# Experts of one batch and capped attention of the next in one block

## The diff under test

The experts' stage of batch b and the projection, norm and capped attention of batch b+1 become one block. Each is written as generators that yield a place on a common scale, and each engine's program takes its next instructions from the generator that stands lowest on it. The order is fixed when the program is built; all waits on semaphores stay.

Each side now has four PSUM banks. The attention takes a head in nine segments of four blocks, with one bank for each of two score buffers, and issues the product with the values three segments behind the scores. The experts have one bank each for the gate and the up product and two for the down products, which are added to X after every step; the high part of a hidden value is made on DVE and not on ACT. The first batch's attention runs alone ahead of the loop, the loop makes three rounds, and the last batch's experts run alone after it, so that the code of a batch stands twice in the program.

To make room, the ternary weights and the split weights of the third layer are made in the setup, stored in DRAM and loaded again in every batch. The next batch's X is loaded half by half as each half of the output has been stored.

```diff
+def blend(*programs):
+    ahead = []
+    for i, p in enumerate(programs):
+        s = next(p, None)
+        if s is not None:
+            ahead.append([s, i, p])
+    while ahead:
+        turn = min(ahead, key=lambda x: (x[0], x[1]))
+        yield turn[0]
+        s = next(turn[2], None)
+        if s is None:
+            ahead.remove(turn)
+        else:
+            turn[0] = max(turn[0], s)
+def weave(*programs):
+    for _ in blend(*programs):
+        pass
...
+class CappedAttention:
+    D, NH, K0, ROWS, GW, NG, NSL, NPB, LAG = 16, 16, 256, 96, 32, 4, 2, 5, 3
+    def __init__(self, nc, c, core, name, norm, QK, V, SVT, Y, consts, banks, when):
+        S = lambda n: core.sem(f"{name}_{n}")
+        self.nc, self.norm, self.QK, self.V, self.SVT, self.Y, self.when = nc, norm, QK, V, SVT, Y, when
+        self.ident, self.identf, self.negk = consts
+        self.place = tile_places(self.NG)
+        self.SEG = segments(SEG0, self.NG, self.place)
+        self.NS = len(self.SEG)
+        sb = lambda n, shape, dt=F32: c.enter_context(sbuf(nc, f"{name}_{n}", shape, dt))
...
+        self.Pb = [sb(f"P{i}", [P, SEG0 * P]) for i in range(self.NPB)]
+        self.Tb = [sb(f"T{i}", [P, SEG0 * P]) for i in range(2)]
+        self.Sp = banks[0:2]
+        self.TP = banks[2][:, :].bitcast(BF16)
+        self.TO = banks[2][:, 0:self.NSL * P]
+        self.O = banks[3]
...
+        def scores(n, s):
+            g = n * NS + s
+            if s == 0:
+                pe.wait_ge(self.untangled, self.turns.index(("q", n)) + 1)
+                if n == 0:
+                    pe.wait_ge(self.zeroed, 2)
+            if g >= 2:
+                pe.wait_ge(self.tanh_done, g - 1)
+            seg, a = self.SEG[s], 0
+            while a < len(seg):
+                kb, qb = seg[a]
+                w = 1
+                while a + w < len(seg) and (a + w) % 4 and seg[a + w] == (kb, qb + w):
+                    w += 1
+                dst = self.Sp[g % 2][:, a * P:(a + w) * P]
+                last = nc.tensor.matmul(dst, self.KT[:, n // 4 % 2, kb * P:(kb + 1) * P],
+                                        self.QT[:, n % 2, qb * P:(qb + w) * P], start=True, stop=qb != kb,
+                                        skip_group_check=True)
+                if qb == kb:
+                    last = nc.tensor.matmul(dst[:, 0:P], self.ident[:, :], self.negk[:, :], start=False, stop=True,
+                                            skip_group_check=True)
+                a += w
+            last.then_inc(self.s_ready, 1)
+        def weigh(n, s):
+            g = n * NS + s
+            pe.wait_ge(self.exp_done, g + 1)
+            if s == 0:
+                pe.wait_ge(self.v_set, n // 4 + 1)
+                if n:
+                    pe.wait_ge(self.o_taken, n)
+                else:
+                    pe.wait_ge(self.norm.vtaken, 1)
+            done = set()
+            for x, (kb, qb) in enumerate(self.SEG[s]):
+                sl, gr = self.place[qb]
+                last = nc.tensor.matmul(self.O[gr * self.GW:(gr + 1) * self.GW, sl * P:(sl + 1) * P],
+                                        self.Vh[:, n // 4 % 2, kb, :], self.Pb[g % self.NPB][:, x * P:(x + 1) * P],
+                                        start=(s == 0 and gr not in done), stop=True, skip_group_check=True)
+                done.add(gr)
+            last.then_inc(self.pv_done, 1)
...
+        for n in range(NH + 1):
+            after = self.split(n + 1) if n + 1 < NH else []
+            for s in range(NS):
+                yield self.seg(n, s)
+                if n < NH:
+                    scores(n, s)
+                if s == 1 and len(after) == 2:
+                    turn(*after[0])
+                if s == 3 and after:
+                    turn(*after[-1])
+                if s >= self.LAG and n < NH:
+                    weigh(n, s - self.LAG)
+                if s < self.LAG and n:
+                    weigh(n - 1, NS - self.LAG + s)
+                if s == 6 and n:
+                    if after:
+                        pe.wait_ge(self.untangled, after[-1][1] + 1)
+                    turn_out(n - 1)
+                    if n == NH:
+                        break
+    def scalar(self, act):
+        nc = self.nc
+        total = self.NH * self.NS
+        for g in range(total + 1):
+            yield self.when(g)
+            if g < total:
+                act.wait_ge(self.s_ready, g + 1)
+                if g >= 2:
+                    act.wait_ge(self.exp_done, g - 1)
+                nc.scalar.activation(self.Tb[g % 2][:, :], self.Sp[g % 2][:, 0:SEG0 * P], ACT.Tanh,
+                                     scale=0.25 / 50.0).then_inc(self.tanh_done, 1)
+            if g:
+                h = g - 1
+                act.wait_ge(self.tanh_done, h + 1)
+                if h >= self.NPB:
+                    act.wait_ge(self.pv_done, h - self.NPB + 1)
+                nc.scalar.activation(self.Pb[h % self.NPB][:, :], self.Tb[h % 2][:, :], ACT.Exp,
+                                     scale=50.0).then_inc(self.exp_done, 1)
...
+    def tensor(self, pe):
+        yield from blend(self.project.tensor(pe), self.norm.tensor(pe), self.attention.tensor(pe))
...
+                moe = Experts(nc, c, core, "h3", ring, X, XT, identf, both("wr"), W["idx"][:, :], eps,
+                              scratch["gates"], given, next_x, stamps((0.0, 0.0), (0.22, 38.0), (1.0, 228.0),
+                                                                       (1.2, 300.0)))
+                ahead = Front(nc, c, core, "next", raw, low, (xt_sent, 16), both("w0qkv"), Y0,
+                              (ident, identf, negk), e50, ROPE[0], lambda s: s)
+                with nc.Block() as block:
+                    @block.sync
+                    def _(sp):
+                        weave(moe.sync(sp))
+                    @block.tensor
+                    def _(pe):
+                        weave(moe.tensor(pe), ahead.tensor(pe))
...
+TERN = {"w0f1": [P, KC, FF], "w0f2": [P, NF, C]}
-SCRATCH = {"wup": [P, KC, UPW], "wdn": [P, NCK, C]}
+SCRATCH = {"wup": [P, KC, UPW], "wdn": [P, NCK, C], "w2": [P, KC, 3 * C], "wa": [P, KC, 3 * C]}
...
+class Experts:
...
+        self.order = []
+        for k in range(len(self.steps)):
+            for n in range(self.upto[k - 1] if k else 0, self.upto[k]):
+                self.order += [("g", n), ("u", n)]
+            if k:
+                self.order += [("d", k - 1, i) for i in range(self.HT)]
+        self.order += [("d", len(self.steps) - 1, i) for i in range(self.HT)]
+        self.place = {x: i for i, x in enumerate(self.order)}
+        self.when = lambda i: pace(i / len(self.order))
...
+        self.pg, self.pu, self.acc = pb("pg"), pb("pu"), [pb(f"acc{i}") for i in range(2)]
+        self.G = [sb(f"g{i}", [P, CH]) for i in range(self.SLOTS)]
+        self.H = [[sb(f"h{x}{i}", [P, 3, CH], FR) for i in range(2)] for x in "hl"]
...
+        def hidden(n, side):
+            k, j, kind, i, u, a, e = self.flat[n]
+            p, h = self.steps[k]
+            if side == 0:
+                if j == 0 and h == 0:
+                    pe.wait_ge(ring.up_loaded[p % 2], 32 * (p // 2 + 1))
+                if n:
+                    pe.wait_ge(self.up_done if self.small(n - 1) else self.gate_done, n)
+            elif self.small(n):
+                return
+            elif n:
+                pe.wait_ge(self.up_done, n)
+            wide = e - a if self.small(n) else P
+            at = a + side * P
+            mms = [m for kc in range(KC) for m in pairs(
+                [w[p % 2][:, kc, at:at + wide] for w in (ring.uph, ring.upl)],
+                [x[:, kc, h * CH:(h + 1) * CH] for x in self.XT])]
+            for q, (w, x) in enumerate(mms):
+                last = nc.tensor.matmul((self.pg, self.pu)[side][:, :], w, x, start=(q == 0), stop=(q == len(mms) - 1))
+            last.then_inc(self.gate_made if side == 0 else self.hidden_made, 1)
+        def down(k, i):
+            p, h = self.steps[k]
+            if i == 0:
+                pe.wait_ge(self.split, upto[k])
+                if h == 0:
+                    pe.wait_ge(ring.down_loaded[p % 2], 32 * (p // 2 + 1))
+                if k == 0:
+                    pe.wait_ge(self.gates_out, NCH)
+            if k and i % 2 == 0:
+                pe.wait_ge(self.added, self.HT * (k - 1) + i + 2)
+            un = ring.units(p)
+            at = slice(i * P, (i + 1) * P)
+            mms = [m for j in range(len(un)) for m in pairs([x[k % 2][:, j, at] for x in self.H],
+                                                            (ring.dnh[p % 2][:, j, :], ring.dnl[p % 2][:, j, :]))]
+            for q, (x, w) in enumerate(mms):
+                last = nc.tensor.matmul(self.bank(i), x, w, start=(q == 0 and i % 2 == 0), stop=(q == len(mms) - 1),
+                                        skip_group_check=True)
+            if i % 2:
+                last.then_inc(self.made, 1)
```

(199 more changed lines are left out.)

1072 lines of the change are left out of this document (665 added, 407 removed).

## The computation

```python
x = layernorm(x + capped_attention(x))     # L0, tanh cap 50
x = layernorm(x + ternary_mlp(x))
x = layernorm(x + scan_mixer(x));  x = layernorm(x + gated_mlp(x))
x = layernorm(x + retention(x));   x = layernorm(x + causal_attention(x))
x = layernorm(x + query_attention(x))
x = layernorm(x + experts(x))              # L3

def capped_attention(x):                   # 16 query heads, 4 key heads, width 16
    q, k, v = rope(rmsnorm(x @ Wq.T)), rope(rmsnorm(x @ Wk.T)), x @ Wv.T
    att = where(causal, q @ k.T / sqrt(16), -inf)
    att = softmax(50 * tanh(att / 50))
    return (att @ v) @ Wo.T + bo

def experts(x):                            # 8 experts of 176, a shared one of 704
    shared = (silu(x @ Sg.T) * (x @ Su.T)) @ Sd.T * sigmoid(x @ sg.T)
    p = softmax(x @ gate.T);  w, e = top_k(p, 2)
    return shared + sum(w_e * (silu(x @ W13g[e].T) * (x @ W13u[e].T)) @ W2[e].T)
```

## The kernel as it stood

| | us |
|---|---|
| time, median of 3 runs | 4337.92 (4322.95 to 4341.38) |
| the profiled execution's own time | 4329.37 |
| its span | 4327.7 |
| PE busy | 3471.5 (80%) |
| ACT busy | 2005.5 (46%) |
| DVE busy | 2254.1 (52%) |
| POOL busy | 881.9 (20%) |

### Its profile

The page is one execution under the profiler, slowest core; times in us unless marked ns, Lnnn a source line. Parts: engine busy times, 40 slices in busy tenths (PEclk is TensorE's granted clock), DMA queues, the critical chain, the costliest instruction groups (busy, mean ns, idle before and its releaser), DMA issues. The chain is left out here.

```text
span 4327.7 us, 81773 instructions
## 1 busy us (share of the span) xinstructions
PE 3471.5 (80%) x31570; PEld 2558.9 (59%) x31634; DVE 2254.1 (52%) x5239; ACT 2005.5 (46%) x2970; POOL 881.9 (20%) x1370
## 2 busy tenths in 40 slices
PE   0678979699668788969957788897995788797998
PEld 0455756477556565646845566564684557565677
DVE  5436558553434556754343545866434364585633
ACT  1684236343286334634239523563424943265342
POOL 2410112202330202120333010212033202121113
PEclk9898989799899898979979879897997989898899
DMA  6000000102200000010300000000030000001012
GB/s 256 8 1 30 6 1 2 42 2 98 67 1 1 30 6 1 1 42 11 124 32 1 30 1 6 2 12 32 23 122 21 1 30 6 1 2 42 1 62 93
DMA packets 47079, 134.97 MB, mean 31 GB/s; under 512 B 7142, under 2 KB 8552, under 8 KB 42888
## 3 DMA queue, kind: packets, MB, share of 16 engines
q1 hardware_dynamic: 46728, 130.24, 8.6%
HBM read 112.79 MB, written 17.43 MB: 30 GB/s over the span
## 5 line engine op out<-in xcount | busy, mean ns | idle before, releaser
L705 DVE TENSOR_REDUCE a_MX<-a_S 128x1 f32<-128x512 f32 (+3 forms) x1152 | 603.3, 553 | 146.7 <-PE a_S L526 86.0
L649 ACT ACTIVATE a_P<-a_S 128x1024 f32<-128x1024 f32 (+1 forms) x480 | 449.2, 938 | 443.6 <-PE a_O L560 214.9
L560 PE MATMUL a_O<-a_P,a_Vh 128*32 128x128 f32 (+1 forms) x11520 | 522.5, 281 | 137.9 <-ACT a_P L649 137.7
L496 PE MATMUL a_S<-a_QT,a_KT 99*128 99x128 bf16 (+6 forms) x3264 | 592.3, 281 | 0.6
L560 PEld LDWEIGHTS a_O<-a_P,a_Vh 128*32 128x32 f32 (+1 forms) x11520 | 348.3, 115 | 236.9 <-ACT a_P L649 173.1
L522 PE MATMUL a_S<-a_KT,a_QT 96*128 96x512 bf16 (+3 forms) x1152 | 406.3, 363 | 38.2 <-DVE a_MX L705 20.9
L496 PEld LDWEIGHTS a_S<-a_QT,a_KT 99*128 99x128 bf16 (+2 forms) x3328 | 280.7, 99 | 149.1 <-issue 64.0
L1951 POOL TENSOR_TENSOR h_hl<-h_g,h_hh 128x512 fp32r<-128x512 f32 (+1 forms) x136 | 176.6, 1299 | 751.7 <-ACT h_hh L1911 750.8
L638 ACT ACTIVATE a_T<-a_S 128x1536 f32<-128x1536 f32 x192 | 278.4, 1451 | 61.4 <-PE a_S L496 39.9
L649 ACT ACTIVATE a_P<-a_T 128x1536 f32<-128x1536 f32 x192 | 282.8, 1475 | 0.0
L502 PE MATMUL a_S<-negkb,ident 128*128 128x128 bf16 x1280 | 250.4, 223 | 15.0 <-issue 10.0
(11 more groups left out here) (368 smaller groups left out, 8273.9 us busy)
## 6 DMA issues: line engine op xcount, KB each, us to landing
h_shares<-gates SPq DMA_DIRECT2D x64, 256.0 KB, 4.4
f3uph<-cut_wup_h SPq DMA_DIRECT2D x16, 768.0 KB, 5.0
f3upl<-cut_wup_l SPq DMA_DIRECT2D x16, 768.0 KB, 6.5
f3dnh<-cut_wdn_h SPq DMA_DIRECT2D x20, 384.0 KB, 3.6
f3dnl<-cut_wdn_l SPq DMA_DIRECT2D x20, 384.0 KB, 4.6
h_shares<-gates SPq DMA_DIRECT2D x48, 96.0 KB, 2.6
X<-in_x SPq DMA_DIRECT2D x4, 1024.0 KB, 5.7
s_w1g_raw<-in_w1g SPq DMA_DIRECT2D x4, 1024.0 KB, 5.0
```

Of the source, the lines that this page charges most:

```text
L496: last = nc.tensor.matmul(dst, KT[0:r, u if kper else 0, j, kb * P:(kb + 1) * P], QT[0:r, u, j, qb * P:(qb + w) * P], start=first, stop=en ...
L560: last = nc.tensor.matmul(O[gr * GW:(gr + 1) * GW, sl * P:(sl + 1) * P], v, p, start=(s == 0 and r == 0), stop=True, skip_group_check=True)
L649: nc.scalar.activation(Pb[(u * NS + s) % NPB][:, 0:w], src[:, 0:w], ACT.Exp, scale=50.0 if cap else scale).then_inc(exp_done, 1)
L705: nc.vector.tensor_reduce(MX[:, qb, (a // 4):(a // 4) + 1], S1[(u * NC + ci) % 2][:, 0:(e - a) * P], AX.X, ALU.max).then_inc(mx_taken, 1)
```

## Timing with the edit

New time over old: 1.0073, so slower.

The changed kernel takes 4365.4 us (median of 6 runs, 4357.99 to 4366.06) against 4334.66 us before (6 runs, 4322.1 to 4341.38). The ratio is 1.0073, 95% interval 1.006 to 1.0086. The two profiled executions, which the table of stretches divides, lie 36.7 us apart, the medians 30.7 us.

What follows compares the result with a forecast made beforehand. The prediction took PE (about 285 us) and ACT (295 us) to bound each shared block together, at about 322 us. From 4338 us, minus 114 at three boundaries plus 58 of single costs gave 4282 us, range 4190 to 4385.

Steps and rivals of the forecast that it cites:

- ACT's busy time in the block: Shared block: ACT has 172 + 79 + 20 (Silu) + 12 (projection) + 12 (routing, closing) = 295 us of work.
- PE's was forecast as 285 us: Shared block: PE has about 285 us of work, since segments of four blocks merge fewer score matmuls.
- The loss on the first attention: First batch's attention, with no experts beside it, pays the narrow segments: plus 30 us.
- The price of the tables: Shared block, ACT: some 26 Silu passes among tanh and exp cost two loads of 1.283 us each, about 67 us.
- a block of 322 us: Shared block: two queues both over 85% full that wait for each other should take about 322 us.
- 5 us of handover: Batch boundary: some 5 us of the handover stay beside the shared block's 322 us.
- The setup was to cost 20 us more: Setup: storing more split weights, in a stretch already moving 263 GB/s for 104 us, costs plus 20 us.
- The last experts were to lose 8 us: Last batch's experts: running with one bank per product costs plus 8 us.
- -114 us at the boundaries: Three batch boundaries: each falls from 365 to 327 us, 38 us less, minus 114 us in all.
- +58 us beside them: Single costs outside the boundaries: setup 20 us, first attention 30 us, last experts 8 us.
- The prediction's rival: Shared block: table loads and PE-ACT lockstep stretch it to 360 us, single costs remain, 4390 us; slower given 0.19.

## Review

### Why the prediction was wrong

**The main cause.** The kernel is 0.73% slower because the three shared blocks together return only 14.7 us, while the costs beside them come to 51.3 us. A boundary, from the experts' first product to the layer that closes the next attention, took 359 us before and takes 350 to 357 us after. It gained so little for two reasons. The first is shown by runs: ACT's work in the block grew from 199 to 279 us. With the experts' gate put through Tanh in place of Silu, so that 52 of a block's 63 table loads of 1.283 us fall away, each block became 23 us shorter and the kernel took 4294.2 us. With one of the three terms of the gate and up products left out as well, each block lost another 24 us; with that term left out alone, only 4 us. So ACT is the limit while both stages run, and PE stands close behind it. The second is read from the trace: 69 us pass at the start of the block before the attention's first tanh. The largest cost beside the blocks is the narrow passes of the first attention, 33 us. Put into the kernel before by themselves, they cost 41 us per attention, 162.7 us in all. With one bank for each of two score buffers a pass has 512 columns, at 1.21 us for a tanh and an exp where a pair of 1536 columns took 2.93 us.

**What held.** ACT's busy time in the block was forecast as 295 us and is 279 us. PE's was forecast as 285 us and is 297 us. The loss on the first attention, which has no experts beside it, was forecast as 30 us and is 33 us. The price of the tables was foreseen, 67 us for the Silu passes against 70.6 us for the 55 loads around Silu and exp.

**The step that failed.** From two queues of 295 and 285 us the prediction made a block of 322 us, with 5 us of handover behind it. That holds the fuller queue at about nine tenths from end to end, a share for which it gave no row, and puts the time in which one of the stages cannot run at nothing. Measured are 69 us ahead of the first tanh, 276 us from the first tanh to the last, and 11 us behind: 356 us. In the middle part the queues are as full as assumed (249 and 243 of 276 us). The lead is not. It holds the projection, the norm and the first head's operands, a chain that took 42 us with the engines to itself. The attention, which has most of ACT's work, can't begin before it ends, and ACT idles for 41 of its 69 us. At nine tenths the 28 us of ACT's work in the lead would take 31 us, so the lead costs 38 us more than the assumption allows. With 6 us more of handover, and less work for ACT than forecast to set against them, that accounts for nearly all of the 29 us by which the block was missed.

Part of the lead is the fixed order itself. The matmul queue stands still in it for 8.5 us, for GpSimd's running sums of V. In the first block the granted clock is 0.50 in the 8 us behind, and there the experts' products stand in front of the first head's transposes. No kernel with another order there was run. Taking experts' steps out of the lead is not the remedy: with a tenth of them ahead of the attention in place of 22 in a hundred, the lead fell to 59 us, the stretch behind it grew by 25 us, and the kernel took 4409.1 us. Whether more of them in the lead would help stays open.

**The single costs.** The setup was to cost 20 us more and costs 1.5 us with the projection behind it. The last experts were to lose 8 us with their single banks and gained 3.5 us. The four middles were to stay as they were and take 20.3 us more. Part of it is in view. The first middle, with the reloads but without a shared block ahead of it, took 2.8 us more, and the three others 5.4 to 6.5 us each. From the second batch on, the layer that closes the attention reaches the next stage 29.7 us after its start, where it took 26.2 us, and its first products wait for 7.6 us and again 3.4 us where before they hardly did; it is there that X and the ternary weights arrive. And while the weights of the third layer are loaded again, behind the scan mixer, the stretch took 48 us at a granted clock of 0.72 where it took 46 us at 0.78, and the one after it 79 us at 0.93 where it took 77 us at 0.98. No kernel without the reloads was run, so the split of the 20 us stays open.

**The sum.** The prediction was -114 us at the boundaries and +58 us beside them. Measured, on the spans, are -14.7 us and +51.3 us (1.5 + 33.0 + 20.3 - 3.5). The costs beside the boundaries came out near by luck: the setup and the last experts were forecast 30 us too dear, and the middles, put at nothing, cost 20 us. The 99 us by which the boundaries were missed are more than the whole distance from 4282 us to 4365 us. The prediction's rival was that table loads and a lockstep of PE and ACT stretch the block to 360 us, for 4390 us (its own terms, 4338 + 58, give 4396). In size that is what happened, within 4 us. Its reasons are shown in part only: the loads were already in the 322 us, and what came on top lies in the lead.

**The table loads.** The Trainium skill, page "ScalarE: Activation LUTs", section "Table sets: the hidden batching unit", says that tables are loaded in named sets, that exp and tanh share one, and that work should be grouped by set; the timeline agrees on the pair, as exp and tanh follow each other without a load, and shows what a Silu between them does, one load ahead of it and one ahead of the next exp. The same page, section "What ACT_TABLE_LOAD costs", gives 1283 ns for the load and about 2.66 us for every switch to a different set. The trace agrees on the load and not on the switch: the load begins 0.02 us after the pass ahead of it, the pass behind it follows 1.30 us later, and a Silu with two switches costs 3.1 us in all. The measurement decides, 1.3 us per switch here.

### What to carry to other kernels

When two stages are to share a block, add up anew what each engine must do inside it, and do not take it from the stages apart: count the activation tables that alternate, and the passes that fewer PSUM banks make narrow. Then time the block by its phases, the chain before the stages can overlap, the stretch of overlap by the fuller queue at the share of it that a trace shows (here 0.90 to 0.95), and the handover, and not by one degree of filling over the whole. If two engines are both near their limit, cutting the work of one shows little, and an experiment needs the second cut beside it (4 us alone, 24 us after the first).

### What the runs showed that was not expected

- The last experts, with one PSUM bank for each product in place of two, are not slower: 165.7 us against 169.2 us. The high part of a hidden value was moved from ACT to DVE in the same change, and the runs don't tell the two apart.
- The setup writes more weights back and still ends in time: up to the first tanh 149.2 us against 147.7 us.
- A later end of the experts costs more than it saves: spread further, they left the attention's stretch at 277 us and made the handover 8 us longer, and the kernel took 4384.5 us.
- A queue in fixed order pays for one late operand with everything behind it: 8.5 us of standing still in the lead of each shared block, and in the first of them then 8 us at a granted clock of 0.50.
